# Encoder attention: queries times kv sums on 32x64 tiles for both block pairs, scores and masked products ahead of the up products, VectorE reordered

### What is the reference?

```python
x = jnp.flip(x, axis=1)
for l in range(6):
    q, k, v = (x @ W[l] + b[l]).reshape(Bx, Lx, 16, 16)     # for Wq, Wk, Wv
    a = causal_linear_attn(elu(q) + 1, elu(k) + 1, v)
    x = layer_norm(x + a.reshape(Bx, Lx, 256) @ Wo[l] + bo[l], g1[l], be1[l])
    y = gelu(x @ W1[l] + b1[l]) @ W2[l] + b2[l]             # 256 -> 1024 -> 256
    x = layer_norm(x + y, g2[l], be2[l])
# causal_linear_attn, in chunks:
A = einsum('bnihd,bnjhd->bnhij', qc, kc) * tril(ones)       # scores, mask
intra = einsum('bnhij,bnjhm->bnihm', A, vc)                 # masked products
inter = einsum('bnihd,bnhdm->bnihm', qc, KV)                # queries times kv sums of earlier chunks
out = (intra + inter) / (den + EPS)
```

### What was edited?

- The four blocks of a tile are ordered by half of the sequence first (both sequences' first halves, then both second halves) where they were ordered by sequence. Loads of x, the transposed keys, the kv sums and the later stage's reads of the encoder's rows follow this order.
- Queries times kv sums are computed once in a tile step, for blocks 0 and 1, with a stationary operand of 32 rows and 64 columns, 16 calls; before they were computed for blocks 0 and 2 with 32x32 tiles, 16 calls each. The rows of Wo are loaded in the order of the new layout, in 8 transfers where it was one.
- VectorE turns the sums to tokens in two instructions of 128x1024, where it was four of 128x512.
- TensorE: the first scores stand ahead of the last down product; each block's scores and attention stand ahead of one up product, and the last up products follow the attention. Up products 5 and 6 write banks of `e_sc`.
- VectorE: the transpose of x stands after the kv sums, the first mask ahead of the turned rows, the statistics and moments of the second layer norm after the second mask. ScalarE: the order of gelu, layer norm and copies follows.

```diff
+
+    UP_SPARE = (5, 4)
+
+    def up_bank(u, m):
+        return UP_SPARE[m - 5] if 0 < u < NT * L - 1 and m in (5, 6) else m % 2
+
+    def h_bank(u, m):
+        j = up_bank(u, m)
+        return ps_pr[j][:, :] if j < 2 else ps_sc[:, j - 2, :]
+
+    def up_freed(u, m):
+        return max(k for k in range(m) if up_bank(u, k) == up_bank(u, m))
 
     def turned_bank(u):
         return ps_sc[:, KV_BANK[0], :] if u == 0 else ps_pr[0][:, :]
...
             load_attn_weights(0, ["Wq"], wq_loaded)
             load_attn_weights(0, ["Wk", "Wv"], raw_qkv_loaded)
-            sp.dma_start(X[:, SB:2 * SB], xv[:, SB:2 * SB]).then_inc(second_loaded, 16)
+            load_x(1, second_loaded)
             load_rows(0, ["bv"], rows_a, bv_loaded)
...
@@ -378,7 +402,7 @@
                     pe.wait_ge(phi_done, 4 * t + 4)
                     for b in range(2):
                         for c in range(KC):
-                            mm = pe.transpose(turned_bank(u)[:, blk(b * KC + c)], qkT[:, KC + c, blk(2 * b + 1)], ident[:, :])
+                            mm = pe.transpose(turned_bank(u)[:, blk(b * KC + c)], qkT[:, KC + c, blk(2 + b)], ident[:, :])
                     mm.then_inc(ktr_full, 1)
                 if prev:
                     mlp_down(2, d, None)
...
@@ -390,49 +414,9 @@
                             for r in range(NR):
                                 rows = slice(r * RH, (r + 1) * RH)
                                 mm = pe.matmul(kv_bank(t, b)[rows, c * 2 * HX:(c + 1) * 2 * HX], ktok[:, b, c, rows],
-                                               vx[:, 2 * b + 1, c * HC + 2 * r:c * HC + 2 * r + 2, 0:HX], start=True, stop=True,
+                                               vx[:, 2 + b, c * HC + 2 * r:c * HC + 2 * r + 2, 0:HX], start=True, stop=True,
                                                skip_group_check=True)
                         mm.then_inc(kv_full, 1)
-
-                if attn and u > 0:
-                    key_values()
-                if mlp:
...
+                if u == 0:
+                    kept_busy(down_bank(3), 10)
+                if prev:
+                    if not attn:
+                        pe.wait_ge(gelu_done, FC * u)
+                    else:
+                        scores(0)
+                    mlp_down(3, d, None)
+                if u == final:
...
+                def mlp_up(m):
+                    if m == 1 and prev:
+                        pe.wait_ge(z_done[2], SB * d + SB)
+                    elif m == 0 and attn and prev:
+                        pe.wait_ge(ktok_done, t + 1)
+                    elif m == 0 and prev:
+                        pe.wait_ge(gelu_done, FC * u - 1)
+                    elif up_bank(u, m) in UP_SPARE:
+                        pe.wait_ge(am_done, 2 * SB * (t + 1))
+                    elif m >= 2:
+                        pe.wait_ge(gelu_done, FC * u + up_freed(u, m) + 1)
+                    if m == 0:
+                        pe.wait_ge(w1_lo, 2 * l + 2)
...
-                def out_block(s, g, rows):
-                    return ps_tr[s % 2][rows, :].rearrange("p (c j i n) -> p c i j n", c=KC, j=NR, n=RH)[:, g // 2, g % 2]
+                def out_block(s, c, i, rows):
+                    first = s % 2 * D + c * P
+                    return ps_tr2[rows, i, first:first + P]
 
                 def attend(s):
-                    attend_all(s)
+                    if s == 0:
+                        attend_all()
+                    if s == 2:
+                        pe.wait_ge(ob_done, 2 * t + 1)
                     attend_masked(s)
 
-                def attend_all(s):
-
-                    if s > 1:
-                        pe.wait_ge(ob_done, SB * t + s - 1)
-                    elif q < 0:
+                def attend_all():
+
+                    if q < 0:
                         pe.wait_ge(xT_hi_done, 2 * KC)
                     elif mlp:
                         pe.wait_ge(yT_lo_done, 2 * u + 2)
-                    if s % 2 == 0:
-                        pe.wait_ge(kv_done, 2 * t + s // 2 + 1)
-                        for g in range(4):
+                    pe.wait_ge(kv_done, 2 * t + 2)
+                    for b in range(2):
+                        for c in range(KC):
                             for a in range(NR):
-                                rows = slice(a * RH, (a + 1) * RH)
-                                pe.matmul(out_block(s, g, rows), kv[rows, s // 2, g // 2, g % 2, :], qkT[rows, g // 2, blk(s)],
-                                          start=(g == 0), stop=False, skip_group_check=True)
+                                rows, cols = slice(a * RH, (a + 1) * RH), slice(a % 2 * 2 * HP, (a % 2 + 1) * 2 * HP)
+                                pe.matmul(out_block(b, c, a // 2, cols), kv[rows, b, c, :, :].rearrange("p h d -> p (h d)"),
+                                          qkT[rows, c, blk(b)], start=(b == 0 and c == 0), stop=False, skip_group_check=True)
 
                 def attend_masked(s):
-                    for g in range(4):
-                        pe.wait_ge(am_done, 2 * (SB * t + s) + (g // 2 if q >= 0 else 1) + 1)
-                        for a in range(NR):
-                            mm = pe.matmul(out_block(s, g, slice(a * RH, (a + 1) * RH)), vx[:, s, g // 2 * HC + 2 * a + g % 2, :],
-                                           weighted(t, s, g // 2, a, g % 2),
-                                           start=(s % 2 == 1 and g == 0), stop=(g == 3), skip_group_check=True)
+                    for c in range(KC):
+                        pe.wait_ge(am_done, 2 * (SB * t + s) + (c if q >= 0 else 1) + 1)
+                        for i in range(2):
+                            for g in range(NR):
+                                a, p = 2 * i + g // 2, g % 2
+                                mm = pe.matmul(out_block(s, c, i, slice(g * RH, (g + 1) * RH)), vx[:, s, c * HC + 2 * a + p, :],
+                                               weighted(t, s, c, a, p),
+                                               start=(s == 2 and c == 0), stop=(c == KC - 1), skip_group_check=True)
                     mm.then_inc(out_full, 1)
 
                 if q < 0:
...
-                if attn and q >= 0:
+                if u == 0:
                     scores(0)
-                if u > 0:
-                    mlp_up(0)
-                    mlp_up(1)
-                ahead = 1 if u == 0 else 0
-                if ahead:
+                if u in (0, final):
+                    if u == final:
+                        mlp_up(0)
+                        mlp_up(1)
                     mlp_up(2)
                 if u == final:
                     cross.x1_transpose(0, cross.early(1))
-                for s in range(SB if q >= 0 else 0):
-
-                    if attn and s + 1 < SB:
-                        scores(s + 1)
-                    if attn:
+                    mlp_up(3)
+                    cross.queries(0, 0, cross.early(2))
+                    for m in range(4, FC):
+                        mlp_up(m)
+                elif q >= 0:
+                    for s in range(SB):
+                        if s + 1 < SB:
+                            scores(s + 1)
                         attend(s)
-                    if mlp:
-                        mlp_up(2 + ahead + s)
-                    if u == final and s == 0:
-                        cross.queries(0, 0, cross.early(2))
-                if mlp:
-                    if not ahead:
-                        mlp_up(6)
-                    if following or not attn:
-                        mlp_up(7)
+                        mlp_up(3 + s if u == 0 else s)
+                    for m in range(FC - 1 if u == 0 else SB, FC):
+                        mlp_up(m)
                 if attn:
                     pe.wait_ge(o_lo, la + 1)
                     for s in range(SB):
...
-                            pe.wait_ge(gelu_done, FC * u + FC)
-                            qk(1)
-                        elif mlp and s == 2:
-                            mlp_up(7)
+                            for j in range(2):
+                                pe.wait_ge(gelu_done, FC * u + max(m for m in range(FC) if up_bank(u, m) == j) + 1)
+                                qk(j)
+                        if u > 0:
+                            for m in range(FC):
+                                if up_bank(u, m) == s + 2:
+                                    pe.wait_ge(gelu_done, FC * u + m + 1)
                         pe.wait_ge(aT_lo_done, 2 * t + s // 2 + 1)
                         for c in range(KC):
                             mm = split3(pe, ps_sc[:, s, 0:D], (aT_hi[:, c, blk(s)], aT_lo[:, c, blk(s)]),
...
+                elif u == 0:
                     gelu(2)
-                for s in range(SB):
-                    if s == 0 and q < 0:
-                        act.wait_ge(raw_1_loaded, 16)
-                        w_m("W1", w1_hi, 0)
-                        w_m("W1", w1_hi, 1)
```

(154 more changed lines are left out.)

86 lines of the change are left out of this document (29 added, 57 removed).

### What did one profiled run look like?

How to read it: one execution, slowest core, us unless ns; L and a number is a source line. 1 busy time by engine, 2 the same in 40 slices (tenths; PEclk the granted TensorE clock), 3 DMA queues, 4 the chain that set the end, 5 groups by cost and what they waited for, 6 DMA issues and landing times. The chain is left out here.

```text
span 1507.2 us, 38734 instructions
## 1 busy us (share of the span) xinstructions
PE 1466.3 (97%) x16021; PEld 1169.7 (78%) x16021; DVE 1236.6 (82%) x2082; ACT 981.4 (65%) x1604; POOL 1023.9 (68%) x970
## 2 busy tenths in 40 slices
PE   9999999999999999999999999999999899998898
PEld 7788888888888888888888888888877566665434
DVE  7888898888988889888898888988885799988547
ACT  4667657676576765667666676575644788887444
POOL 4656667766677666776667766677568699986534
PEclk9999999999999999999999999999999899999999
DMA  5210002100121001210012100010106445543001
GB/s 138 72 41 8 19 26 72 42 14 19 26 72 41 16 18 27 71 43 14 17 26 72 43 15 16 26 44 18 36 15 150 148 155 164 161 147 87 1 1 56
DMA packets 91766, 82.00 MB, mean 54 GB/s; under 512 B 17652, under 2 KB 79816, under 8 KB 91592
## 3 DMA queue, kind: packets, MB, share of 16 engines
q1 hardware_dynamic: 91456, 79.49, 18.2%
q10 hardware_dynamic: 136, 0.04, 0.0%
HBM read 50.79 MB, written 14.68 MB: 43 GB/s over the span
## 5 line engine op out<-in xcount | busy, mean ns | idle before, releaser
L880 POOL TENSOR_TENSOR e_h_lo<-e_h_f,e_h_hi 128x512 fp32r<-128x512 f32 x192 | 260.6, 1365 | 199.4 <-ACT e_h_hi L652 196.4
L651 ACT ACTIVATE e_h_f<-e_pr,e_h_bias 128x512 f32<-128x512 f32 x192 | 131.9, 687 | 217.2 <-PE e_pr L194 212.7
L1001 DVE TENSOR_TENSOR e_am<-e_sc,c_amask 128x1024 f32<-128x1024 f32 x184 | 216.5, 1217 | 47.1 <-PE e_sc L453 47.1
L2022 DVE TENSOR_REDUCE x_mx<-x_psS 128x4 f32<-128x1024 f32 x128 | 154.5, 1211 | 30.2 <-PE x_psS L1606 30.2
L192 PE MATMUL e_tr<-e_W_hi,e_h_hi 128*128 128x256 f32 x576 | 165.4, 287 | 1.0 <-POOL e_h_lo L880 1.0
L192 PE MATMUL e_pr<-e_yT_hi,e_W_hi 128*128 128x512 f32 x384 | 165.9, 432 | 0.1
L193 PE MATMUL e_tr<-e_W_lo,e_h_hi 128*128 128x256 f32 x576 | 162.9, 283 | 0.0
L194 PE MATMUL e_tr<-e_W_hi,e_h_lo 128*128 128x256 f32 x576 | 162.9, 283 | 0.0
L1774 ACT ACTIVATE x_ex<-x_psT 128x1024 f32<-128x1024 f32 x128 | 131.0, 1023 | 45.5 <-PE x_psT L1628 43.3
L193 PE MATMUL e_pr<-e_yT_lo,e_W_hi 128*128 128x512 f32 x384 | 151.0, 393 | 0.0
L194 PE MATMUL e_pr<-e_yT_hi,e_W_lo 128*128 128x512 f32 x384 | 149.7, 390 | 0.0
(11 more groups left out here) (316 smaller groups left out, 4427.2 us busy)
## 6 DMA issues: line engine op xcount, KB each, us to landing
e_raw_m<-in_L_attn_W_dram SPq DMA_DIRECT2D x12, 1024.0 KB, 5.5
x_qs<-query_rows SPq DMA_DIRECT2D x48, 256.0 KB
e_x_raw<-e_x_blocks SPq DMA_DIRECT2D x352, 32.0 KB, 1.9
x_ks<-key_rows SPq DMA_DIRECT2D x48, 128.0 KB, 2.8
query_rows<-x_q_hi SPq DMA_DIRECT2D x16, 256.0 KB, 2.3
query_rows<-x_q_lo SPq DMA_DIRECT2D x16, 256.0 KB, 2.3
x_ctok<-in_ctx_dram SPq DMA_DIRECT2D x8, 256.0 KB, 2.9
x_xo<-in_x_dram SPq DMA_DIRECT2D x8, 256.0 KB, 2.8
```

Source lines behind the costliest of these rows:

```text
L651: act.activation(h_f[:, m % HR, :], ps_pr[m % 2][:, :], ACT.Gelu, bias=h_bias[:, l * FC + m:l * FC + m + 1])
L880: pool.tensor_tensor(h_lo[:, m, :], h_f[:, m % HR, :], h_hi[:, m, :].bitcast(F32), ALU.subtract).then_inc(h_lo_done, 1)
L1001: dve.tensor_tensor(am[:, s % 2, c, :, :, :], ps_sc[:, :, c * 2 * P:(c + 1) * 2 * P].rearrange("p r (h n) -> p r h n", n=P), amask[:, :].u ...
L2022: dve.tensor_reduce(mx[:, N % 2, :, 0:HG].rearrange("p i (a h) -> p h a i", a=2)[:, pair], ps_s[pair][:, :, :].rearrange("p a (i j) -> p a ...
```

### What were the times without the change?

| what | before |
| --- | --- |
| median of 3 runs | 1510.44 us |
| the profiled execution, its time / its span | 1508.9 us / 1507.2 us |
| TensorE matmul busy | 1466.3 us (97%), 16021 instructions |
| VectorE busy | 1236.6 us (82%) |
| ScalarE busy | 981.4 us (65%) |
| GpSimd busy | 1023.9 us (68%) |
| granted TensorE clock, mean | 0.996 |
| waits of TensorE between 100 and 960 us that the trace names | 1.4 us, 4 times, output projection for VectorE's low part |

### What happened to the run time?

The edit saved 1.7% of the run time.

The changed kernel takes 1482.92 us (median of 4 runs, 1482.03 to 1485.17) where the kernel before, timed with it, takes 1509.93 us. The ratio is 0.9825 with a 95% interval of 0.981 to 0.9839: 27.0 us less.

A forecast was written before the change was run, and what follows sets the result against it. TensorE was taken to bound the encoder, busy 199.65 of 200 us. From 1510.4 us, 24.2 came off for the halved block and 3 for switches, and 6 were added for VectorE's lateness: 1489 us, range 1478 to 1502.

The forecast's parts named there:

- TensorE is the limit, and only its queue counts: Encoder: TensorE busy 199.65 of 200 us, VectorE 170.78; the change pays only by taking work or switching off TensorE's queue.
- The block of 32x64 tiles would take as long as one of 32x32: Queries times kv sums: block stays near 1.01 us, one replaces two, saving 24.2 us over 24 attention tiles.
- tiles which share columns still run side by side: Queries times kv sums, argued from score products; rival: no overlap at fp32, block 2.02 us, kernel 1526 us, slower 0.08.
- one instruction costs the queue the same whatever its width: Queries times kv sums: 32 instructions of the same 128 columns on 32x64 tiles serve both block pairs, near 1.01 us.
- Switches between kinds of product: TensorE's queue: one or two switches fall away, perhaps 0.1 us each, saving 2 to 5 us; 3 in the sum.
- VectorE's lateness: Statistics and moments before the third mask, about 3 us: TensorE up to 0.7 us early at fourth scores, 23 tiles; 6 us.
- a remark that more up products cover the last stretch of VectorE's work: End of the tile step: VectorE's later tail is covered by more up products; no separate size given.
- The forecast's terms other than the block: Whole kernel: switches between kinds of product save 3 us, VectorE's late arrival costs 6 us.

### Why was the prediction right?

The main cause of the gain of 27.0 us is that the block of queries times kv sums shrank on a TensorE that is busy for 199.6 of 200 us: from twice 1.01 us to once 1.03 us in each of 24 attention tiles, 24 x 0.99 = 23.8 us. That such a block counts almost in full was measured in the new order too: with the same calls sorted so that the block took 0.41 us longer, the kernel took 1493.5 us and not 1484.6, 8.9 us for 24 x 0.41 = 9.8. The forecast was 1489 us in a range of 1478 to 1502, and 1482.9 us were measured.

- TensorE is the limit, and only its queue counts: held. It was busy for 199.65 of 200 us before and for 199.56 after.
- The block of 32x64 tiles would take as long as one of 32x32, 24.2 us less in all: held, 1.03 us and 23.8 us. That tiles which share columns still run side by side, argued from the scores, held too: 32x32 tiles arranged so that pairs of them shared a column group took the same time as tiles all apart, 1484.1 and 1484.6 us.
- The picture behind it was that one instruction costs the queue the same whatever its width, so that half the instructions are half the time. That was wrong. The size of the term came out right because a wide call holds its two places no longer than a narrow one holds its one, and the forecast did not argue from this: in that part it was luck. With 32x32 tiles and twice the calls, in the new layout, the kernel took 1484.6 us and the block 1.08 us. What counts is how much of the array a run of calls covers. Before the change all calls lay on four 32x32 places of the array, rows a with columns a. Both forms in the new layout cover eight, one with four wide calls, the other with eight narrow ones. When the old kernel's 32 calls were sent to eight places in two banks, in its old order and with sums that land in wrong places of the output, its blocks went from 1.01 to 0.60 us and the kernel from 1508.7 to 1493.7 us. Two banks alone are not it: with two banks in use from the start but the calls sorted so that one set of four places came before the other, the block took 1.49 us and began at the slow rate. The Trainium skill, "TensorEngine Tiling (Array Packing)", section Key Properties, says that different tiles can execute weight loads and matmuls in parallel; the trace agrees, with 12 instructions of 32x32 tiles under way per 0.1 us on four places and 24 on eight.
- Switches between kinds of product would save 2 to 5 us: this term was mis-sized. One run of up products between other products fell away, 0.21 us in each step, but the first scores now stand right behind the transposes of x, which hold the queue 0.17 us longer. The difference is 0.04 us in a step, about 1 us.
- VectorE's lateness would cost 6 us, from 0.7 us at the fourth scores: this term was mis-sized too, and placed wrongly. The statistics and moments took 2.1 us and not 3, since the small add that took 1.09 us in the step read before took 0.17 us. The fourth scores started without a stop; 0.18 us fell to the masked products behind them, for the pair's transpose, about 4 us in all.
- Stops that went away were not counted, apart from a remark that more up products cover the last stretch of VectorE's work. A wait for gelu in the last up products fell away, about 0.27 us in each step, 5.7 us; the output projection starts its second half 0.10 us earlier in each step, 2 us, and in five steps another 0.5 us earlier, 2.5 us. Over the 21 steps that have the same phases, the kernel takes 27.8 us less: 20.6 us from the block, 10.2 us from the up products and 4.6 us from the output projection with the next queries, less 3.6 us at the scores, 3.7 us at the transposes and 0.3 us elsewhere. Ahead of these steps it loses 2.8 us, for a reason not sought, and behind them it gains 1.3 us, which gives the 26.3 us between the two profiled executions. The forecast's terms other than the block were to cost 3 us and gained 3.2 us (27.0 - 23.8); that is the 6 us between 1489 and 1482.9.
- VectorE's order is near the path all the same. With the statistics and moments moved ahead of the second mask the kernel took 1502.1 us; TensorE then waited 0.76 us for that mask. And with the old order of the engines beside the new tiles it took 1520.9 us, slower than before the change: the transposes by pairs start the last stretch of VectorE's work later, 10.2 us from the last masked products to the last low part where it was 8.7 us, and the output projection waited 15.8 us for it between 100 and 960 us. The early attention is what covers this. The forecast saw that cover but did not see that it was necessary. The new order with the old tiles was not run, so what the order gives without the new layout stays open.

### What carries over to other kernels?

The small matmuls of this kernel were limited by the places they used. For such calls, count the 32x32 places that a run of them covers, not the calls, and spread them over columns as well as rows. Here tiles of different rows that share columns wrote different banks; one bank for both was not tried. A change that makes one engine cheaper may join outputs, and so let the next engine start later; give the work that can cover it a place behind before judging the saving. And a sum that comes out near the measured time does not prove its mechanism: here the number held, one run overturned the reason, and terms of several us cancelled.

### What did the runs show of the hardware that was not expected?

Fp32 products of 32x32 tiles with 128 columns left the queue at one instruction per 32 ns on four places (32 in 1.01 us) and per 17 ns on eight (64 in 1.08 us), with the new layout's two banks on eight. Wide calls gained little over narrow ones on the same eight places: 32 instructions on four tiles of 32x64, the same work, took 1.03 us. Calls at new places did not queue behind earlier calls for busy places: with the calls sorted by place, a second series of starts, as regular as the first (about 0.11 us from group to group), began 0.49 us after the first, which then had three of its eight groups still to start; 26 instructions were under way in 0.1 us in the middle, where each set alone shows 12. That the second series is the second set of places is read from the starts, as the records do not carry the place. Whether sixteen places would halve the block again was not tried.
